# A mixture-of-experts decoder layer: loading the next block's expert number behind the up product of this block

### What does this kernel compute?

```python
gates = jax.nn.sigmoid(xf @ Wg)
vals, idx = jax.lax.top_k(gates, TOP_K)
vals = vals / vals.sum(axis=-1, keepdims=True)
w = jnp.zeros((T, E), x.dtype).at[jnp.arange(T)[:, None], idx].add(vals)
shared = jax.nn.silu(xf @ Ws1) * (xf @ Ws3) @ Ws2
h = jax.nn.silu(jnp.einsum('td,edf->tef', xf, We1)) * jnp.einsum('td,edf->tef', xf, We3)
routed = jnp.einsum('tef,efd,te->td', h, We2, w)
out = (shared + routed) / (N_SHARED + TOP_K)
```

### What does the change do?

The expert number of block n + 1 is loaded in step n, after the up product of block n has been issued and ahead of the drain and the down product of block n - 2. The number of block 0 (a shared one, a constant) is taken ahead of the loop. `expert` itself is unchanged: for a routed block it is one `value_load`, with a wait for the sort ahead of the first block of each half.

```diff
             rows_in(1)
-            e = {}
+            e = {0: expert(0)}
             for n in range(N + 2):
                 if n < N:
-                    e[n] = expert(n)
                     up(n, e[n])
+                if n + 1 < N:
+                    e[n + 1] = expert(n + 1)
                 drain(n)
                 if n >= 2:
                     down(n - 2, e[n - 2])
```

### What did one profiled run look like?

One profiled execution on the slowest core, in us unless ns is written; L12 is line 12 of the kernel. 1 busy time (PEld: TensorE's weight loads), 2 busy tenths in 40 slices (PEclk: granted clock), 3 DMA queues, 4 the chain that ended last, 5 costly groups with the idle time before them and its releaser, 6 DMA issues.

```text
span 708.4 us, 25720 instructions
## 1 busy us (share of the span) xinstructions
PE 650.2 (92%) x10344; PEld 554.4 (78%) x10344; DVE 535.6 (76%) x1391; ACT 412.6 (58%) x974; POOL 321.7 (45%) x330
## 2 busy tenths in 40 slices
PE   6999999997999999999999999999599999999960
PEld 3777777776988989999999899978467777777740
DVE  7899999966788788888788998865464444777973
ACT  3677776643665666666666656655445555556630
POOL 4457666526233333331222237774047304772772
PEclk9999999998999999999999999999899999999995
DMA  8222121001300000000000001110612432331322
GB/s 259 84 64 64 44 63 44 3 3 45 93 18 25 24 10 25 25 9 10 11 10 10 3 10 35 36 36 27 167 54 83 117 107 66 88 108 46 90 75 59
DMA packets 52098, 38.10 MB, mean 54 GB/s; under 512 B 3984, under 2 KB 48528, under 8 KB 51984
## 3 DMA queue, kind: packets, MB, share of 16 engines
q1 hardware_dynamic: 47888, 28.07, 13.8%
q0 software_dynamic: 4096, 8.40, 4.1%
HBM read 19.94 MB, written 16.52 MB: 51 GB/s over the span
## 4 chain that ended last, share of the span: by engine, by line
PE 73%; DVE 13%; POOL 4%; issue 3%; ACT 3%; DMA 2%; POOLq 0%; ACTq 0%; DVEq 0%
PE banks L1001 5%; PE banks L1158 5%; PE banks L1028 5%; PE banks L170 4%; PE banks L1003 4%; PE banks L1002 4%; PE banks L226 4%; PE banks L1049 4%; PE banks L1038 3%; POOL ff_back L1685 3%; PE banks L147 3%; PE banks L1160 3%; PE banks L1159 3%; DVE ca_top L1274 2%; DVE ca_prob L1278 2%
## 5 line engine op out<-in xcount | busy, mean ns | idle before, releaser
L1661 POOL TENSOR_TENSOR ca_prob<-ca_prob,ca_rsum 128x1024 f32<-128x1024 f32 x32 | 60.9, 1903 | 163.9 <-DVE ca_rsum L1286 163.8
L1390 DVE TENSOR_TENSOR ff_hidden<-ff_gated,banks 128x256 f32<-128x256 f32 x110 | 46.2, 420 | 63.0 <-ACT ff_gated L1599 62.3
L1685 POOL DMA_INDIRECT ff_back<-y_sorted,rt_pos x64 | 61.3, 958 | 69.0 <-DMA y_sorted<-ff_rows 50.4
L322 POOL TENSOR_TENSOR sa_prob<-sa_logit,sa_top 128x512 f32<-128x512 f32 x64 | 65.4, 1043 | 58.0 <-DVE sa_top L270 58.0
L561 POOL DMA_INDIRECT x_sorted<-act,rt_pos x64 | 62.2, 972 | 47.3 <-DVE rt_pos L546 29.3
L1001 PE MATMUL banks<-ca_t_hi,ca_wqk 128*128 128x256 f32 x256 | 77.7, 303 | 2.9 <-issue 2.0
L1599 ACT ACTIVATE ff_gated<-banks 128x256 f32<-128x256 f32 x110 | 42.2, 384 | 55.6 <-PE banks L1160 55.4
L1003 PE MATMUL banks<-ca_t_lo,ca_wqk 128*128 128x256 f32 x256 | 73.4, 287 | 0.0
L1002 PE MATMUL banks<-ca_t_hi,ca_wqk 128*128 128x256 f32 x256 | 73.3, 286 | 0.0
L1536 ACT ACTIVATE ca_o<-banks 128x512 fp32r<-128x512 f32 x64 | 34.8, 596 | 51.0 <-PE banks L1049 51.0
L1158 PE MATMUL banks<-w_hi,ca_t_hi 128*128 (+1 forms) x110 | 54.5, 495 | 5.9 <-DVE ff_hidden L1390 2.8
(11 more groups left out here) (215 smaller groups left out, 1965.4 us busy)
## 6 DMA issues: line engine op xcount, KB each, us to landing
x_sorted<-zeros SPq DMA_DIRECT2D x9, 512.0 KB, 3.0
ff_rows<-x_sorted SPq DMA_DIRECT2D x8, 512.0 KB, 5.9
y_sorted<-ff_rows SPq DMA_DIRECT2D x8, 512.0 KB, 3.3
ca_cn<-in_ctx SPq DMA_DIRECT2D x16, 128.0 KB, 2.1
ca_w_raw<-in_L_ffn_We SPq DMA_DIRECT2D x16, 128.0 KB, 2.2
w<-in_L_ffn_We SPq DMA_DIRECT2D x2, 512.0 KB, 5.2
x_sorted<-act,rt_pos POOLq DMA_INDIRECT x64, 2.3
ff_back<-y_sorted,rt_pos POOLq DMA_INDIRECT x64, 2.6
```

Source lines behind the costliest of these rows:

```text
L322: nc.gpsimd.tensor_tensor(heads(prob[:, i % 2, part]), heads(logit[:, i % 2, part]), over_keys(top[:, i % 2, hs]), ALU.subtract).then_inc( ...
L1390: nc.vector.tensor_tensor(hidden[:, n % 2, :], gated[:, n % 2, :], ps_u[n % 2][:, FF:2 * FF], ALU.mult).then_inc(f["mul"], 1)
L1661: nc.gpsimd.tensor_tensor(heads(prob[:, p, :]), heads(prob[:, p, :]), over_keys(rsum[:, p, :]), ALU.mult).then_inc(s["norm"], 1)
L1685: nc.gpsimd.indirect_dma_start(back[half][:, kth, t, :], None, h["y"], bass.IndirectOffsetOnAxis(h["pos"][:, kth, t:t + 1], 0)).then_inc(h ...
```

### How long did it take before?

| what | before |
|---|---|
| median of three runs | 707.39 us |
| profiled execution, its own time | 710.11 us |
| its span in the profile | 708.4 us |
| mean granted clock of TensorE | 0.972 |
| TensorE matmul busy | 650.2 us (92%) |
| VectorE, ScalarE, GpSimd busy | 535.6, 412.6, 321.7 us |
| TensorE matmul busy from 540 to 592 us | 49.98 of 52.00 us |
| TensorE matmul busy from 592 to 651 us | 56.59 of 59.00 us |
| idle of the weight loads ahead of line 1158, 500 to 652 us, put down to "issue" | 19.4 us, 60 times |

### Did it help?

Faster: a run takes 0.98% less time than it did.

The kernel after takes 700.51 us (median of four runs, 699.86 to 701.32), against 707.39 us before: a ratio of 0.9902, 95% interval 0.9885 to 0.9919. That is 6.9 us, or 1.0%, less. The profiled execution itself took 700.55 us.

A forecast was written before the change was run, and what follows sets the result against it. It took TensorE in routed blocks to be bounded more by its instruction stream than by matmuls; 1.83 us a block becoming about 1.68 saves 77 times 0.15, 11.5 us. Predicted 696.5 us, 80% range 690 to 704.

The forecast's parts named there:

- The cause of the gain: Routed blocks, TensorE: the number's load behind the waiting down product delays the next up product; most of 19.4 us idle goes.
- The one gap that the forecast was read from: Before the change: down product let go at 606.14 us, next up product's weights at 607.48, after 0.53 us idle "issue".
- it reaches the end: Last routed store starts the second half's gathers, so the gain passes through; first half's 36 gathers take 45 us, no new bound.
- what a routed block would still cost: Routed blocks: 1.83 us becomes about 1.68, as the first blocks' extra work stays; 77 times 0.15 is 11.5 us.
- the 8 us allowed for another reason: Load and register work, about 0.6 us, nearly fit under 0.7 us of up matmuls; part returns ahead of the down product.
- The way to the other side: Load holds back every block's down product by 0.2 us; 78 such gaps outweigh the saving, 711 us; slower given 0.07.

### Why was the prediction right, and where its size was off?

The prediction was 696.5 us with a range of 690 to 704; measured were 700.51 us, 6.9 us faster than before where 10.9 us were forecast.

**The cause of the gain was named rightly.** The forecast said that the sequencer stands at the down product until ScalarE's copy of the hidden rows is there, that the load queued behind it makes the next up product late, and that behind the up product it falls into time in which the sequencer would stand anyway. What shows it: a kernel that loads the number just as early but ahead of the up product took 707.92 us beside 707.80 us of the kernel before, with 19.0 us of idle ahead of the up product as before the change (19.4 us); behind the up product that idle is zero and the time 700.51 us. So the main cause is the place of the load in TensorE's stream, and not that the number is known sooner. The sequencer's own records show the rest: before, in the median of 78 blocks, the up product's address was ready 1.22 us after the copy had ended, since the load came in between, and after the change 0.55 us; the load then ran from 606.6 to 607.2 us in the step that was read, and the next copy ended at 607.37 us. The one gap that the forecast was read from, 0.53 us, followed a load that took 515 instead of 302 ns; the 60 gaps are 0.32 us in the mean.

How much of the delay before was the wait itself is less sure. With the down product at a fixed address and the load in its old place the kernel took 701.88 us beside 706.45 us, where 689 to 697 us had been expected. There the load came about 0.25 instead of 0.41 us after the copy, since the down product's address work no longer lay in between, but the sequencer still waited for the same copy at the hidden transposes. The Trainium skill, "Perfetto Trace Analysis", section "Sequencer Loop", has engine instructions wait for their semaphores in a queue, while control instructions are run by the sequencer. The traces agree: the address work of the down product starts only when the copy is done, and where the down product needs no such work it follows the copy by 0.04 instead of 0.13 us.

**That it reaches the end was right.** The routed stretch became 6.8 us shorter (148.67 to 141.85 us), and the 57 us from its last store to the end are the same in both traces; GpSimd's gathers were no new bound.

**The size was off in one term: what a routed block would still cost.** The forecast took 1.83 us to become 1.68 us a block, 11.5 us in all (707.4 less 11.5 is 695.9; it stood at 696.5); it became 1.75 us. Of the 19.4 us of gaps it thus let about 8 us stay or come back, because the load would not quite fit under the up product. The usual load did fit: with 76 of the 78 loads left out and the work on the addresses kept, the usual period was the same 1.59 us. What came back in every block was something else, the down product's address work: it lies behind its wait, inside the loop from down product over the hidden transposes and the copy to the next down product. With that work left out too the loop took 1.51 us, and from the first routed block's up product to the last's the time fell from 128.5 to 121.8 us. That these 7 us are near the 8 us allowed for another reason was luck. Not allowed for were the long loads: nine of the 78 took 0.6 to 0.93 instead of 0.3 us, and the block behind most of them lasted about 2.1 us. Without the loads the kernel takes 0.9846 of the time before instead of 0.9902; 0.9846 of 707.4 us is 696.5 us, so the long loads are about the 4.0 us that were missing.

**The way to the other side** was that the load would hold back the down product by 0.2 us in every block. It does so by about 0.5 us in one block in eight and not at all in the others, so it took back part of the gain but could not outweigh it.

### What carries over to other kernels?

Where a register is loaded on an engine whose instructions wait, look for the point at which the sequencer stands next, and put the load ahead of that point, behind work that keeps the engine busy meanwhile; loading it a block early at the same point was worth nothing here (707.92 us). Address work for a register-indexed operand was done behind the wait of its instruction in this kernel, so it lengthened the loop that the wait is in: 0.08 us a block, seen as "issue". An experiment that takes loads away can take the address work away with them; the number of instructions tells. And where a few instructions of a kind take three times as long as the rest, lay their times beside the transfers that run then: their spacing here is that of the stores, as the next section shows.

### What was not expected of the hardware?

After the change the load of an expert's number takes about 0.30 us, but 0.9 us at seven blocks, mostly eight apart, that lie in the same places when all loads read one address (936 ns at most there). So the address is not what makes them long. Their times fall together with the stores of finished blocks to DRAM, which are issued mostly once in eight blocks. The store next to the long load at 597.99 us, and what moved from 597.5 to 599.5 us (queue, kind: packets, MB, share of 16 engines):

```profile
597.02 0.36 SPq L929 DMA_DIRECT2D y_sorted<-ff_rows  x1
...
q1 hardware_dynamic: 827, 0.42, 74.2%
```

The packets of this store run from 0.9 to 3.0 us after its issue. After the change nine loads start 0.9 to 1.2 us after such an issue, and these nine took 0.60 to 0.93 us; of the other 69 only the first, which runs while rows are read in, took more than 0.37 us (0.495). Before the change nine loads start 2.1 to 2.5 us after an issue, where the store is nearly over; they took 0.31 to 0.60 us, and one 0.895 us, with rows of the second half being read in as well. So the place behind the up product also moved these loads from the end of a store to its beginning, which fits their being longer there. A fixed number of instructions between long loads does not fit: with the down product at a fixed address there are two instructions fewer in a block, and the long loads are at the same blocks. That the store makes the load long is not shown beyond this coincidence, since no kernel was run without the stores or with the loads kept clear of them.
